# Mixture of experts: outputs of the last seven pairs of experts, not three, made in the step of their second expert

## What was changed

`outputs_at` gives other items for steps 55 to 63. Before, the pairs of items (63, 64) and (65, 66) have their outputs in the step of their second item, and items 67 and 68 one each in steps 68 and 69. After, all six pairs from (55, 56) to (65, 66) do, and the pair (53, 54) keeps its old step, 55. Nothing else differs: every engine takes its order of work, and the order of the PSUM slots, from this function.

```diff
             if n >= NI - 1:
                 return range(n - 1, n)
-            if n >= NI - 6:
-                return range(n - 1, n + 1) if (n - SH) % 2 else range(n - 2, n) if n == NI - 6 else range(0)
+            if n >= NI - 14:
+                return range(n - 1, n + 1) if (n - SH) % 2 else range(n - 2, n) if n == NI - 14 else range(0)
             return range(n - 2, n) if n >= SH + 2 and (n - SH) % 2 == 0 else range(0)
```

## What the kernel has to compute

```python
up = jnp.einsum('ecd,edh->ech', x_disp, w_up)          # (64, 256, 512) x (64, 512, 128)
g_r, v_r = jnp.split(up, 2, axis=-1)
h_r = jax.nn.silu(g_r) * v_r
out_r = jnp.einsum('ech,ehd->ecd', h_r, w_down)        # (64, 256, 64) x (64, 64, 512)
y_ts = out_r[flat_e, pos_c]
y_ts = jnp.where(valid[:, None], y_ts, 0.0)
routed = (y_ts.reshape(N, TOPK, C) * w[:, :, None]).sum(axis=1)
return (shared + routed).reshape(B, T, C)
```

## The kernel as it stood

| | us |
|---|---|
| time, median of 3 runs | 1293.1 (1292.34 to 1293.23) |
| profiled execution, own time | 1293.66 |
| its span | 1291.9 |
| PE busy | 1256.4 (97%) |
| DVE busy | 997.9 (77%) |
| ACT busy | 919.9 (71%) |
| POOL busy | 512.7 (40%) |

### Its profile

The page is one execution under the profiler, slowest core; times in us unless marked ns, Lnnn a source line. Parts: engine busy times, 40 slices in busy tenths (PEclk is TensorE's granted clock), DMA queues, the critical chain, the costliest instruction groups (busy, mean ns, idle before and its releaser), DMA issues. The chain is left out here.

```text
span 1291.9 us, 24164 instructions
## 1 busy us (share of the span) xinstructions
PE 1256.4 (97%) x8128; PEld 1059.3 (82%) x8128; DVE 997.9 (77%) x1891; ACT 919.9 (71%) x1643; POOL 512.7 (40%) x508
## 2 busy tenths in 40 slices
PE   7999999999999999999999999999988999999896
PEld 5888799889889989989989989989866787777642
DVE  4723688789889979979979979979866777776387
ACT  5521589878878868868868868878833887778343
POOL 0002233234524524524533533542543666666412
PEclk9999999999999999999999999999999999999999
DMA  8788456212424424423423433443568999997598
GB/s 275 253 294 279 164 184 228 75 42 82 149 65 139 142 72 136 128 87 108 146 85 101 155 89 90 156 134 122 174 257 296 390 387 387 368 345 254 236 427 334
DMA packets 90951, 253.14 MB, mean 196 GB/s; under 512 B 16824, under 2 KB 39480, under 8 KB 87504
## 3 DMA queue, kind: packets, MB, share of 16 engines
q1 hardware_dynamic: 70608, 196.78, 45.5%
q0 software_dynamic: 17920, 50.62, 10.2%
q10 hardware_dynamic: 2304, 4.20, 0.8%
HBM read 177.87 MB, written 134.91 MB: 242 GB/s over the span
## 5 line engine op out<-in xcount | busy, mean ns | idle before, releaser
L963 ACT ACTIVATE p_hi<-slot 128x512 fp32r<-128x512 f32 x512 | 278.5, 596 | 108.7 <-PE slot L1590 105.4
L803 POOL TENSOR_TENSOR p_lo<-prob,p_hi 128x512 fp32r<-128x512 f32 x128 | 165.9, 1296 | 442.0 <-ACT prob L965 441.8
L1603 PE MATMUL slot<-k_stack,q_stack 128*128 128x512 f32 x1024 | 300.1, 415 | 0.0
L980 ACT ACTIVATE prob<-prob,row_min 128x1024 f32<-128x1024 f32 x256 | 296.8, 1159 | 0.1
L1303 DVE TENSOR_TENSOR p_lo<-slot,p_hi 128x512 fp32r<-128x512 f32 x384 | 251.2, 682 | 52.9 <-ACT p_hi L963 51.4
L1590 PE MATMUL slot<-ident,prob 128*128 128x128 f32 x2048 | 265.8, 273 | 1.3 <-ACT prob L980 1.3
L1628 PE MATMUL pv_acc<-p_hi,v_pair 128*128 128x256 f32 x1024 | 263.0, 290 | 2.6 <-POOL p_lo L803 1.8
L1628 PE MATMUL pv_acc<-p_lo,v_pair 128*128 128x256 f32 x1024 | 253.7, 281 | 0.0
L1590 PEld LDWEIGHTS slot<-ident,prob 128*128 128x128 f32 x2048 | 229.5, 141 | 1.9 <-issue 1.7
L1628 PEld LDWEIGHTS pv_acc<-p_hi,v_pair 128*128 128x128 f32 x1024 | 192.6, 188 | 16.0 <-issue 5.6
L1628 PEld LDWEIGHTS pv_acc<-p_lo,v_pair 128*128 128x128 f32 x1024 | 192.7, 188 | 12.9 <-issue 3.4
(11 more groups left out here) (194 smaller groups left out, 1975.7 us busy)
## 6 DMA issues: line engine op xcount, KB each, us to landing
disp_hbm<-zero_hbm SPq DMA_DIRECT2D x64, 518.0 KB, 6.4
rows_all<-disp_hbm SPq DMA_DIRECT2D x64, 518.0 KB, 12.2
y_hbm<-zero_hbm SPq DMA_DIRECT2D x48, 512.0 KB, 4.3
got<-y_hbm SPq DMA_DIRECT2D x15, 1536.0 KB, 19.2
q_stack<-q_hbm SPq DMA_DIRECT2D x128, 128.0 KB, 3.0
up_pair<-in_L_ffn_w_up SPq DMA_DIRECT2D x32, 512.0 KB, 10.7
down_w<-in_L_ffn_w_down SPq DMA_DIRECT2D x32, 256.0 KB, 12.8
q_hbm<-q_hi SPq DMA_DIRECT2D x8, 512.0 KB, 2.7
```

Source lines behind the costliest of these rows:

```text
L803: e.tensor_tensor(p_lo[1][:, 2:4, :], prob[:, m % 2, :, (4 * u + 2) * P:(4 * u + 4) * P], p_hi[1][:, 2:4, :].bitcast(F32), ALU.subtract).t ...
L963: e.activation(p_hi[b][:, two, :], view[:, two, :], ACT.Copy).then_inc(a_phi, 1)
L980: e.activation(keys, keys, ACT.Exp, bias=row_min[:, me % 2, j, 1:2], scale=-1.0, accum_out=row_sum[:, me % 2, j, half:half + 1]).then_inc( ...
L1603: made = e.matmul(slot[:, n * BANK:(n + 1) * BANK], qs[:, part, j * P:(j + 1) * P], k_stack[:, ms % H, keys], start=part == 0, stop=part == 1)
```

## On the chip

New time over old: 1.0017, so close to no change.

The changed kernel takes 1295.22 us (median of 34 runs, 1292.63 to 1296.71), the kernel before 1293.14 us (median of 34, 1290.48 to 1294.16). The ratio is 1.0017, with an interval of 1.0011 to 1.0022: 2.1 us slower. The profiled execution of after took 1296.71 us, the slowest of its 34, so it shows more loss than a typical run.

A forecast was written before the change was run, and what follows sets the result against it. TensorE (PE) was taken to bound the loop at 6.69 us per pair; four intervals of the 7.06 us ring cost 1.5 us, softened by GpSimd to 1.3, added to 1293.1: 1294.4 us, range 1292.8 to 1296.0.

The forecast's parts named there:

- the ring: Late-order loop, from down products through ScalarE, VectorE and hid to the next: repeats every 7.06 us, not 6.69; four intervals, 1.5 us.
- PE bounds the old loop: Down products of successive pairs in the old order: 6.69 us apart, with no idle time of PE before them.
- the switch of order only moves: Where two pairs lie 4.40 us apart: moves from step 64 to step 56, with no cost added for it.
- GpSimd's stores would soften the loss: Behind the loop: better spread stores, the last starting 0 to 1 us later, so 1.3 us is added in all.
- The loads of `got`: Behind GpSimd's last stores: to begin about as before the change.
- The way to a faster kernel: GpSimd's store backlog sets the end, shortened by one store of about 1.3 us: 1291.8 us; over 0.2% faster: 6%.

## Looking back

### Why the prediction was right, and where it fell short

**Main cause.** The changed kernel is slower, by 2.1 us (1295.22 against 1293.14 us; 1.4 to 2.8 by the interval of the ratio), because the late order closes a dependency ring of 7.05 us, where TensorE alone needs about 6.67 us per pair of experts (the mean of eight intervals before: 53.4 us). When the outputs of a pair are made in the step of its second expert, the ring runs: down products, ScalarE's two copies, the high part of the next rows, the low part, two small operations (hit and row_at), hid, the next down products. Four intervals more pay 0.38 us each, 1.5 us in all. Two runs show it. With nineteen pairs in the late order, not seven, the kernel took 1299.85 us, and fifteen intervals in a row were 7.04 to 7.06 us. With only the two small VectorE operations moved out of the ring in those same nineteen pairs, hid started 0.30 us sooner behind the low part, the intervals fell by the same 0.30 us, to 6.75 us, and the kernel took 1294.36 us. That is within 1.1 us of the old order, where the nineteen late pairs had lost 7.1 us, each against the kernel before measured beside it.

**That PE bounds the old loop, at 6.69 us per pair: right.** In the last eight intervals of the old order the kernel before kept 6.62 to 6.71 us, 6.67 in the mean, with no idle time of PE before the down products.

**That the ring, read from one interval at the end of the loop, would repeat at 7.06 us: right.** The changed kernel has 7.05 or 7.06 us in four of its five late intervals. The single interval before could be used because the flip missing from it was not on the ring: the extra PE work falls into PE's idle time, which went from 1.18 us to 0.3 us.

**That the switch of order only moves, at no cost: this step failed.** The two pairs at the switch lie 4.4 us apart wherever it stands, but their four outputs need four free buffers at once. Around step 63 the loads are almost over and stores land in 2.6 to 3.2 us; around step 55 the DMA engines were 0.86 busy, a store took 7.21 us to land, and a copy waited 1.53 us for it. In the profiled execution this made the first interval 8.72 us instead of 7.06. With two more output buffers that interval was 7.08 us, no copy waited for a store, and the late order cost 1.47 us over the old one with the same buffers (1294.93 against 1293.46 us). The profiled execution was the slowest of 34, and the other profiled kernels with four buffers and an early switch have such waits of 0.2 to 0.6 us only. In the median 0.6 us is left over the ring's 1.5 us (2.1 - 1.5). That fits a store wait that differs from run to run, but it was not shown: 1.5 us alone also lies within the interval of the measured loss.

**That GpSimd's stores would soften the loss by about 0.2 us: not borne out.** GpSimd's last store was to start 0 to 1 us later and started 2.5 us later (1214.2 against 1211.7), since the last down products came 3.2 us later. Its backlog was shorter, but little: the last store started 9.35 us behind the last down products, 10.03 us before. The loads of `got` (the rows of `y_hbm` for the sums per token), forecast to begin about as before, began 3.2 us later, the last shared sum came 3.2 us later, and the span grew by 3.1 us: what the loop lost was lost to the end.

**The size.** 1.3 us was forecast, 2.1 us measured, inside the range. The forecast was the ring's 1.5 us less 0.2 us of softening. The ring measured 1.5 us in the trace; the softening did not come, and the store wait at the switch was not in the sum. So the ring carries the forecast, and the range had room for the other two.

**The way to a faster kernel, a shorter backlog of stores and no ring where flips are present: did not happen.** With the flips present the ring is as long as without them, and the shorter backlog did not bring the last store forward.

A last point, on how such a gap is read. The Trainium skill, "Perfetto Trace Analysis", section "Optimization Strategy", says that the same gap repeating on the engine that should be saturated can mean too little SBUF or PSUM for the next tile. Two causes stood beside each other here. The gap that came once was one of buffers, and two more buffers removed it. The gap that repeated was not one of output buffers in SBUF: with two more of them the interval stayed at 7.05 us, and it fell to 6.75 us when two operations left the ring. The number of PSUM slots was not varied.

### What to carry to other kernels

Before an output is moved one step closer to its producer, write down the cycle from that product through every in-order queue back to the next such product, copies and unrelated operations included, and compare its length with the period of the bounding engine: 7.05 against 6.67 us decided this case. A single occurrence in the old trace, at the end of the loop, can measure it. A point where two groups of outputs follow closely needs free buffers for both; in this kernel it cost nothing where the DMA engines were quiet and up to 1.53 us of waiting where they were 0.86 busy. Small operations whose result is needed much later should stand where their engine waits, not ahead of the product that the bounding engine waits for.

### What the runs showed that was not expected

An indirect store of GpSimd took from 2.6 us to land in the quiet end of the loop to 7.21 us where the DMA engines were 0.86 busy. And moving two operations in VectorE's queue to the end of the next step, 0.34 us of work per pair, changed the time of the kernel with nineteen late pairs by 5.5 us, while the same two operations placed right behind hid in the changed kernel closed another cycle, through the slot of the next flip, with intervals of 6.93 us in the mean.
